# Norm stages with statistics a turn ahead of the apply, split float32 products in the blocks, masks moved to GpSimd in attention, and expert rows stored in token order

### Which function is being tuned?

```python
# layer 0
h = layernorm(x) * (1 + ca) + sa
x = x + ga * local_attention(h)     # 16 heads of 8, a band of +-64 tokens in 256
h = layernorm(x) * (1 + cb) + sb
x = x + gb * moe(h)                 # 8 experts of width 352, the best 2 per token, silu(W1 h) * (W3 h), W2
# layer 1
h = layernorm(x) * (1 + ca) + sa
x = x + ga * blocks(h)              # 8 blocks on 16 chunks of 512 tokens:
    # Q = elu(x Wq + bq) + 1;  K = elu(x Wk + bk) + 1;  value = x Wv + bv
    # KV = sum_s(K * value);  V = Q * KV / (Q * sum_s(K) + eps)
    # x = ln(gelu(V Wo + bo) + x);  x = ln(gelu(gelu(x W1 + b1) W2 + b2) + x)
h = layernorm(x) * (1 + cb) + sb
x = x + gb * (h @ w_ffn + b)        # one matrix, a low-rank product added in
```

### What was edited?

Norm stages read X without a copy, keep three sets of statistics, and VectorE applies chunk t-1 after the statistics of chunk t; the attention inputs do the same. In attention the key-side scores get no mask product: GpSimd zeroes the entries outside the band in the exponentials, and the products with the values come one round later. A row of `rows_in` carries two more numbers, its expert and its place; each expert tile is stored by four indirect transfers to `rows_out` in token order, and the mixing reads it by 16 plain loads. In the blocks the q, k, v and hidden products are each three float32r products (high x high, high x low, low x high); VectorE makes the high parts, GpSimd the low parts, and the pipeline has 7 extra steps in place of 5, with all queues in a new order.

```diff
 # norm stages, VectorE (attention inputs alike)
-            def turn(i, p, first=True, mid=True, last=True):
-                    dve.wait_ge(pe_xt, i + 1)
-                    ln_stats(nc, dve, ln[p], ps_x[p], chain, i, var, EPS_LN)
...
-                    dve.wait_ge(rstd, i + 1)
-                    ln_apply(nc, ln[p], z[:, p, :], ps_x[p]).then_inc(dve_z, 1)
+            for t in range(-1, NCH + 3):
+                if mode == LAST:
+                    at(join, t + 1)
+                at(stats, t)
+                if mode == EXPERTS_IN:
+                    at(take_rows, t - 2)
+                if mode == LAST:
+                    at(add, t - 3)
+                at(apply, t - 1)
 # attention
                 if k:
                     pe.wait_ge(act_p, R * (i - 1) + r)
-                    masked(ps_ks)
+            def keep(slot, cols, pattern, base, sign):
+                n = cols.stop - cols.start
+                return nc.gpsimd.affine_select(probs[:, slot, :, cols], probs[:, slot, :, cols], [[0, 2], [pattern, n]],
+                                               ALU.is_ge, 0.0, base=base, channel_multiplier=sign)
+            def near(i, r):
+                pool.wait_ge(act_p, R * i + r + 1)
+                pool.sem_inc(pool_go, 1)
+                keep(r % 4, slice(0, WINDOW), 1, WINDOW, -1)
+                keep(r % 4, slice(WINDOW, KEYS), -1, 0, 1)
+                keep(r % 4, slice(KEYS, KEYS + P), 1, 0, -1)
+                keep(r % 4, slice(KEYS + P, 2 * KEYS), -1, 0, 1).then_inc(pool_p, 1)
 # experts
-                        nc.gpsimd.indirect_dma_start(back[:, c % 2, which, k * P:(k + 1) * P], None, m.rows_out[:, :],
-                                                     bass.IndirectOffsetOnAxis(ap=m.place[:, which, t:t + 1], axis=0)).then_inc(gathered[c % 2], 16)
+            for j in range(NTILES):
+                done(pool, dve_to, j)
+                done(pool, dve_y, j)
+                for k in range(KT):
+                    nc.gpsimd.indirect_dma_start(m.rows_out[:, :], bass.IndirectOffsetOnAxis(ap=target[:, j % 2, k:k + 1], axis=0),
+                                                 y_rows[:, j % 2, k * P:(k + 1) * P], None).then_inc(stored[j % 2], 16)
+            for c in range(NCH):                                                  # SyncE
+                done(sp, dve_mix, c - 2, 2)
+                rows = m.rows_out[2 * c * CH:2 * (c + 1) * CH, :].rearrange("(k p w) f -> p k w f", p=P, w=2)
+                sp.dma_start(back[:, c % 2], rows).then_inc(fetched[c % 2], 16)
 # blocks, TensorE
+            def product(out, w_high, w_low, n, k, high, low):
+                slot, cols = (n // NCH) % 2, slice(k * P, (k + 1) * P)
+                nc.tensor.matmul(out, w_high[:, slot, cols], high[:, n % 2, :], start=True, stop=False)
+                nc.tensor.matmul(out, w_high[:, slot, cols], low[:, n % 2, :], start=False, stop=False)
+                return nc.tensor.matmul(out, w_low[:, slot, cols], high[:, n % 2, :], start=False, stop=True)
 # blocks, the two operands
+                nc.gpsimd.tensor_tensor(xb_low[:, n % 2, :], XB[:, chunk(n)], xb_high[:, n % 2, :].bitcast(F32), ALU.subtract).then_inc(pool_xl, 1)
+                nc.gpsimd.tensor_tensor(x1_low[:, n % 2, :], x1[:, n % 4, :], x1_high[:, n % 2, :].bitcast(F32), ALU.subtract).then_inc(pool_x1l, 1)
+                nc.vector.tensor_copy(xb_high[:, n % 2, :], XB[:, chunk(n)]).then_inc(dve_xh, 1)
+                nc.vector.tensor_copy(x1_high[:, n % 2, :], x1[:, n % 4, :]).then_inc(dve_x1h, 1)
 # blocks, ScalarE
             def step(s):
...
+                at(negative_k, s)
+                at(log_den, s - 1)
+                at(exp_k, s)
+                at(deltas, s - 1)
+                at(exp_q, s)
+                nc.scalar.preload_act_table(ACT.Gelu_apprx_tanh)
+                at(scale_2, s - 6)
+                at(gelu_2, s - 5)
+                at(gelu_h, s - 4, 0)
+                at(scale_1, s - 3)
+                at(gelu_h, s - 4, 1)
+                at(gelu_h, s - 4, 2)
+                at(gelu_h, s - 4, 3)
+                at(gelu_1, s - 1)
+                nc.scalar.preload_act_table_set("natural_log_exp_and_others")
```

More of the change, by code:

```diff
@@ L211, in run_norm_phase, with cols, done, at @@
         banks = [ctx.enter_context(nc.psum_tensor(f"n{mode}_bank{k}", [P, CH], F32)) for k in range(8)]
[L212 to L219, removed]
+        ps_x, ps_z, ps_ht, ps_gate, ps_out = banks[0:3], banks[3:5], banks[5:7], banks[7], banks[5:7]
+        z, h, y = (sb(k, [P, 2, CH]) for k in ("z", "h", "y"))
+        ln = [LnBuffers(sb, f"ln{p}") for p in range(3)]
+        pe_xt, var, rstd, dve_z, pe_zt, act_h, chain = (sem(k) for k in (
+            "pe_xt", "var", "rstd", "dve_z", "pe_zt", "act_h", "chain"))
         if mode == EXPERTS_IN:
-            dve_h = sem("dve_h")
+            pe_ht, pe_gate, dve_ht = sem("pe_ht"), sem("pe_gate"), sem("dve_ht")
         if mode == LAST:
-            x_kept, act_y, stored = sem("x_kept"), sem("act_y"), sem("stored")
+            joined, pe_ffn, act_y, dve_out, stored = (sem(k) for k in ("joined", "pe_ffn", "act_y", "dve_out", "stored"))
         block = ctx.enter_context(nc.Block())
[L226 to L234, removed]
+        def cols(c):
+            return slice(c * CH, (c + 1) * CH)
+        def done(eng, signal, n):
+            if n >= 0:
+                eng.wait_ge(signal, n + 1)
+        def at(part, c):
+            if 0 <= c < NCH:
+                part(c)
         if mode == LAST:
@@ L238, in _ @@
             def _(sp):
[L239 to L247, removed]
+                for c in range(NCH):
+                    done(sp, dve_out, c)
+                    sp.dma_start(m.out[:, cols(c)], m.X[:, cols(c)]).then_inc(stored, 16)
@@ L261, in power @@
[L261 to L278, removed]
+            for c in range(NCH):
+                done(pool, var, c)
+                nc.gpsimd.tensor_tensor(ln[c % 3].rstd[:], ln[c % 3].var[:], m.neg_half[:], ALU.pow).then_inc(rstd, 1)
@@ L305, in _, with to_tokens, to_features @@
-            if follows:
-                pe.sem_inc(pe_out, 1)
-            turns(pe, turn)
+            def to_tokens(c):
+                if mode == LAST:
+                    done(pe, joined, c)
+                done(pe, dve_z, c - 3)
+                transpose_tiles(nc, ps_x[c % 3], m.X[:, cols(c)], m.ident).then_inc(pe_xt, 1)
+            def to_features(c):
+                done(pe, dve_z, c)
+                done(pe, act_h, c - 2)
+                transpose_tiles(nc, ps_z[c % 2], z[:, c % 2, :], m.ident).then_inc(pe_zt, 1)
@@ L309, in _ @@
+            for t in range(-1, NCH + 2):
+                at(to_tokens, t + 1)
+                if mode == EXPERTS_IN:
+                    at(gate, t - 2)
+                if mode == LAST:
+                    at(feed_forward, t - 2)
+                at(to_features, t - 1)
         @block.scalar
         def _(act):
[L311 to L331, removed]
+            def scale_shift(c):
+                done(act, pe_zt, c)
+                if mode == EXPERTS_IN:
+                    done(act, pe_gate, c - 2)
+                if mode == LAST:
+                    done(act, pe_ffn, c - 2)
+                dst = m.XB[:, cols(c)] if mode == BLOCKS_IN else h[:, c % 2, :]
+                modulate(nc, m, dst, ps_z[c % 2], layer, shift, c).then_inc(act_h, 1)
@@ new lines, in gain @@
+            def gain(c):
+                done(act, pe_ffn, c)
+                done(act, dve_out, c - 2)
+                for b in range(2):
+                    s, col = slice(b * S, (b + 1) * S), slice(c * 2 + b, c * 2 + b + 1)
+                    ins = nc.scalar.activation(y[:, c % 2, s], ps_out[c % 2][:, s], ACT.Identity, bias=m.gain_bffn[:, col],
+                                               scale=m.mod[:, 1, 5, col])
+                ins.then_inc(act_y, 1)
+            for t in range(NCH + 2):
+                if mode == LAST:
+                    at(gain, t - 2)
+                at(scale_shift, t - 1)
@@ L359, in _, with join @@
-            if mode == EXPERTS_IN:
[L360 to L364, removed]
-                dve.wait_ge(pe_out, NCH + 1)
-                nc.vector.tensor_copy(m.logits[:], ps_out[0][:]).then_inc(dve_out, 1)
+            def join(c):
+                for b in range(2):
+                    s = slice(c * CH + b * S, c * CH + (b + 1) * S)
+                    ins = nc.vector.scalar_tensor_tensor(m.X[:, s], m.XB[:, s], m.mod[:, 1, 2, c * 2 + b:c * 2 + b + 1], m.X[:, s],
+                                                         ALU.mult, ALU.add)
+                ins.then_inc(joined, 1)
@@ new lines, in stats, with apply, take_rows @@
+            def stats(c):
+                done(dve, pe_xt, c)
+                done(dve, rstd, c - 3)
+                ln_stats(nc, dve, ln[c % 3], ps_x[c % 3], chain, c, var, EPS_LN)
+            def apply(c):
+                done(dve, rstd, c)
+                done(dve, pe_zt, c - 2)
```

(155 more changed lines are left out.)

439 lines of the change are left out of this document (213 added, 226 removed).

### Where does the old version spend its time?

The page is one execution under the profiler, slowest core; times in us unless marked ns, Lnnn a source line. Parts: engine busy times, 40 slices in busy tenths (PEclk is TensorE's granted clock), DMA queues, the critical chain, the costliest instruction groups (busy, mean ns, idle before and its releaser), DMA issues. The chain is left out here.

```text
span 3464.1 us, 53587 instructions
## 1 busy us (share of the span) xinstructions
PE 2834.2 (82%) x15920; PEld 1595.7 (46%) x15920; DVE 2033.5 (59%) x7279; ACT 2098.0 (61%) x3467; POOL 1251.8 (36%) x1684
## 2 busy tenths in 40 slices
PE   5799999999720499951279999999999999999954
PEld 4455555555610255530235555555555555555522
DVE  5566666666530133322467777777777777777744
ACT  2377677677100122210178888888888888888832
POOL 1000000000247200037545555555555555555521
PEclk9799999999555799975589999999999999999975
DMA  3300000000011233321000000000000000000000
GB/s 117 131 1 0 0 0 0 0 0 1 0 42 52 98 116 126 123 69 53 23 19 1 10 1 3 8 3 8 3 8 1 10 1 3 8 1 1 1 13 36
DMA packets 39331, 94.32 MB, mean 27 GB/s; under 512 B 7898, under 2 KB 9840, under 8 KB 38896
## 3 DMA queue, kind: packets, MB, share of 16 engines
q1 hardware_dynamic: 25344, 65.24, 5.5%
q0 software_dynamic: 8192, 16.79, 1.6%
q10 hardware_dynamic: 5616, 10.23, 0.8%
HBM read 59.19 MB, written 33.03 MB: 27 GB/s over the span
## 5 line engine op out<-in xcount | busy, mean ns | idle before, releaser
L1231 PE MATMUL blk_bank<-h,wb 128*128 128x512 f32 x1024 | 523.3, 593 | 0.0
L1224 PE MATMUL blk_bank<-x,wb 128*128 128x512 f32 x1024 | 523.0, 593 | 0.0
L86 DVE TENSOR_SCALAR z<-blk_bank,blk_mv,blk_rstd 128x128 f32<-128x128 f32 x1024 | 349.6, 404 | 111.4 <-POOL blk_rstd L1385 109.2
L1312 ACT ACTIVATE h<-blk_bank,wb 128x512 f32<-128x512 f32 x512 | 336.6, 686 | 98.1 <-PE blk_bank L1224 98.1
L692 ACT ACTIVATE probs<-ps_ks 128x768 f32<-128x768 f32 x256 | 207.8, 812 | 198.8 <-PE ps_ks L551 198.1
L743 DVE TENSOR_REDUCE mx<-ps_qs 128x4 f32<-128x768 f32 x256 | 244.7, 956 | 103.7 <-PE ps_qs L551 93.7
L1048 DVE TENSOR_TENSOR ex_hid<-ex_ps,ex_act_s 128x512 f32<-128x512 f32 (+1 forms) x117 | 80.7, 690 | 342.1 <-PE ex_ps L981 342.1
L1224 PEld LDWEIGHTS blk_bank<-x,wb 128*128 128x128 f32 x1024 | 184.9, 191 | 184.2 <-issue 183.5
L717 POOL COPY v_aug<-v_all 128x256 f32 (+1 forms) x32 | 12.8, 403 | 709.8 <-PE ps_pv L594 698.1
L1231 PEld LDWEIGHTS blk_bank<-h,wb 128*128 128x128 f32 x1024 | 184.7, 191 | 182.1 <-issue 180.8
L965 POOL DMA_INDIRECT ex_back<-rows_out,ex_place x128 | 120.9, 945 | 403.4 <-DMA rows_out<-ex_y_rows 362.9
(11 more groups left out here) (216 smaller groups left out, 7169.2 us busy)
## 6 DMA issues: line engine op xcount, KB each, us to landing
ex_w<-in_w_exp SPq DMA_DIRECT2D x39, 544.0 KB, 3.7
ex_x_rows<-rows_in SPq DMA_DIRECT2D x39, 256.0 KB, 3.9
rows_out<-ex_y_rows ACTq DMA_DIRECT2D x39, 256.0 KB, 2.0
rows_in<-zeros SPq DMA_DIRECT2D x19, 512.0 KB, 5.1
wb<-in_wb SPq DMA_DIRECT2D x8, 581.0 KB, 3.8
x_in<-in_x SPq DMA_DIRECT2D x16, 256.0 KB, 2.8
X<-in_x SPq DMA_DIRECT2D x16, 256.0 KB, 2.9
out<-n_out SPq DMA_DIRECT2D x16, 256.0 KB, 2.0
```

The lines of the kernel that those rows point to most:

```text
L86: ins = nc.vector.tensor_scalar(z[:, s], ps[:, s], ln.mv[:, k, 0:1], ln.rstd[:, k:k + 1], ALU.subtract, ALU.mult)
L1224: nc.tensor.matmul(ps_h[j][:], weights_b(n)[:, D + j * P:D + (j + 1) * P], x1[:, n % 3, :], start=True, stop=True).then_inc(pe_h[j], 1)
L1231: mm = nc.tensor.matmul(ps_f[:], weights_b(n)[:, D + FF + j * P:D + FF + (j + 1) * P], h[:, n % 2, j, :], start=(j == 0), stop=(j == 3))
L1312: nc.scalar.activation(h[:, n % 2, j, :], ps_h[j][:], ACT.Gelu_apprx_tanh, bias=bias_b(n, 3 + j)).then_inc(act_h[j], 1)
```

### How long did it take before?

| what | value |
|---|---|
| median of three runs | 3471.65 us |
| the profiled execution | 3466.27 us, span 3464.1 us |
| PE (TensorE) busy | 2834.2 us, 82% |
| ACT (ScalarE) busy | 2098.0 us, 61% |
| DVE (VectorE) busy | 2033.5 us, 59% |
| POOL (GpSimd) busy | 1251.8 us, 36% |
| mean granted TensorE clock | 0.899 |

### What was expected?

The prediction took TensorE to bound blocks and attention, indirect transfers the gather, and engines waiting in turn the norm stages. Its terms summed to -355 us, giving 3115 us, range 2990 to 3240.

### Faster or slower?

The kernel now needs 10.7% less time.

The changed kernel takes 3101.74 us, the median of four runs (3097.99 to 3102.75), against 3470.81 us for the kernel before in the same runs: a ratio of 0.8934, with a 95% interval of 0.8918 to 0.8949. The profiled execution after has a span of 3100.7 us, 363.4 us less than the 3464.1 us before. Busy: TensorE 2628.8 us (2834.2 before), VectorE 2156.7 (2033.5), ScalarE 2090.8 (2098.0), GpSimd 1934.5 (1251.8). The time that went is where engines waited, and on TensorE.

A forecast was written before the change was run, and what follows sets the result against it.

The forecast's parts named there:

- Rows back after the experts: After the experts, 128 indirect gathers of about 1.2 us become stores under the expert tiles, leaving 16 plain loads: -95 us.
- 16 loads of some 4 us: After the experts, the plain loads forecast to remain once the 160 us of indirect transfers become stores.
- Blocks: In the blocks, seven split products bring TensorE from 12.0 to 10.5 us a chunk; 11.2 us a chunk expected: -95 us.
- so ScalarE becomes the limit: In the blocks, TensorE at 10.5 us a chunk falls below ScalarE's 10.7 us, which then limits.
- a margin for queue waits: In the blocks, four engines near 10 us with in-order queues miss the floor, giving 11.2 us a chunk.
- two fill steps: In the blocks, two more pipeline fill steps, already counted in the forecast -95 us.
- Last norm: In the last norm stage, with the apply a turn later, VectorE alone should set the turn: -55 us.
- Norm ahead of the experts: In the norm before the experts, with the apply a turn later, VectorE alone should set the turn: -30 us.
- inputs and the norm ahead of the blocks: In the attention inputs and the norm before the blocks, the apply comes a turn later: -30 us for both together.
- VectorE alone should set the turn: In the norm stages and attention inputs, applying a turn later leaves VectorE as limit: -30, -55 and -30 us.
- Attention: In attention, TensorE is busy 18.9 of 20 us and half of the mask products go: -50 us.
- The strongest way to slower: In attention, each GpSimd selection costs over 1.2 us, making a 5 us round and about 3780 us; slower had chance 0.04.

### Why was the prediction right, and where its steps were not?

The forecast was 3115 us, and the changed kernel took 3101.74 us. The main cause of the 369 us is that in four stages the work that set the pace was made shorter or put under other work: the split products in the blocks (-114.4 us for the stage), the rows stored during the expert tiles in place of gathered after them (-111.1 us), the last norm with its statistics ahead of the apply (-56.2 us), and the key masks taken off TensorE in attention (-54.1 us). Together that is 336 of the 363.4 us between the two traces. Runs that undid or isolated one thing show this for the blocks, the rows and the masks; for the last norm it is argued from the traces. That the sum came within 14 us is in part luck: three norm and input stages gained 33 us less than forecast, and the blocks and the rows some 35 us more.

**Rows back after the experts: forecast -95 us, measured -111.1 us, and the reason was right.** The forecast said that GpSimd's issue of 128 indirect transfers, about 1.2 us each, set the stage; in the trace they start 1.26 us apart. With the gather alone replaced by plain loads of as many bytes, the kernel before fell by 121.8 us and the stage from 172.3 to 53.0 us. The 156 indirect stores that do this work now keep GpSimd busy for 0.96 us each, but they lie under the expert tiles, which did not get longer (350.0 us against 353.2). The term is 16 us too small mainly because the forecast set the 160 us of the transfers for the whole stage, which took 172.3 us with its start and its last mixing. The 64 us that it left for 16 loads of some 4 us came close to the 61.3 us measured by luck: VectorE waited only 3.0 us for loads after the first, and what is left is 11.6 us until the first rows are back and VectorE's mixing at 2.9 us a chunk, 35.9 of 40 us busy.

**Blocks: forecast -95 us, measured -114.4 us; the step that failed is "so ScalarE becomes the limit".** The forecast took three passes for three quarters of a float32 product, 0.2 us less each, and TensorE for 10.5 us a step, under ScalarE's 10.7. The passes start 0.233 us apart, so a product costs 0.70 us in place of 0.86, the seven save 1.1 us in place of 1.5, and TensorE needs 12.05 - 1.1 = 10.9 us: it stays the limit, at 797.9 of 800 us busy and a step of 11.09 us. With two of the three passes left out the step fell to 10.60 us and the time by 55.3 us, ScalarE busy for 793 of 800 us: that is the limit the forecast had put one change too early. That the forecast's 11.2 us a step lies so near is luck: it came from a margin for queue waits, and TensorE's own time filled it.

The Trainium skill, "FP8 and Floating Point Precision", section "TensorE Precision Notes", counts four passes through the array for a true float32 product. The trace agrees: a product starts 0.86 us after the one before, and 0.86 us is four passes of 0.215 us at a granted clock of 1.00. The Trainium skill, "TensorE: Matmul & The Clock Gate", section "Back-to-back issue gap", gives 518 cycles at 2.4 GHz, 216 ns, as the gap of a product of 512 columns taken by itself, and about 131 ns for one in a stream with its weight loads. Here, in such a stream, a float32 pass at 215 ns agrees with the first figure and not with the second, a split pass at 233 ns is 17 ns longer than the first, and the measurement decides.

The gain of the blocks is also two terms of opposite sign, which the forecast had only as a loss of two fill steps. With the split products put back to float32 and all the rest of the change kept, the kernel takes 3280.11 us: the split is worth 178 us, and the new order, the two more steps, the casts and the subtractions take 64.6 us of that back. Some 63 us of those are 0.49 us a step (12.54 against 12.05 us), nearly all of it one wait of TensorE for VectorE's apply; that this apply is late because a VectorE instruction before it waits out GpSimd's subtraction is argued from the trace and was not tried.

**Last norm: forecast -55 us, measured -56.2 us.** The forecast was that VectorE alone would set the turn, and it does: 55.4 of 60 us busy, 4.2 us a chunk. No run took the parts of this stage's change one by one, and its granted clock rose too, from 0.59 in a stretch before to 0.81 in one after, so how much of the gain the earlier statistics alone bring is not shown.

**Norm ahead of the experts: forecast -30 us, measured -5.5 us; inputs and the norm ahead of the blocks: forecast -30, measured -21.7 us. The step that failed is "VectorE alone should set the turn".** That holds in the norm ahead of the blocks, where VectorE's queue has nothing of a recent chunk ahead of the next apply: it gained 12.8 us and has VectorE at 37.0 of 40 us. Ahead of the experts the copy of rows stands in front of the apply and waits for TensorE, ScalarE and TensorE on the chunk applied one turn earlier. So the loop over the engines was kept, only with other links. With that copy issued behind the apply, and nothing else changed in this stage, it fell from 90.8 to 69.7 us. TensorE's clock is the second thing that the forecast left out. In the trace before, this stage ran at 0.50 with TensorE busier (14.7 of 20 us) than VectorE (12.7), so VectorE alone could not set a turn there. With the copy moved, the turn was 4.68 us at 0.50, with TensorE busy for 9.5 of 10 us, and 3.4 us at 1.00, with VectorE busy for 9.5 of 10.

The inputs gained 8.9 us, and the same move of the copy of v brought only 2.8 us more. There, too, TensorE had more to do than VectorE (27.3 against 24.9 of 40 us before the change, at a clock of 1.00). By the trace TensorE now waits each turn 0.67 us for ScalarE's scaling of the chunk and 0.19 us for ScalarE's copy of k of the chunk before, as q and k have lost their second banks. What either is worth stays open.

**Attention: forecast -50 us, measured -54.1 us.** The forecast said that TensorE was the limit and that half of the mask products would go. With the two mask products put back the kernel takes 53.2 us more. TensorE's work per round fell by 0.31 us (466 of 500 us over 177 rounds before, 446 over 192 after), but the round only by 0.22 us: TensorE now idles for 54 of 500 us, 30 of them in waits for VectorE's maxima. The strongest way to slower, selections that cost over 1.2 us each, did not come: they take 318 ns for 128 elements and 408 ns for 256, 1.45 us a round of 2.6 us.

### What carries over to other kernels?

Look for a stage in which one engine issues one slow thing after another with all others idle (here 128 indirect transfers of 1.26 us), and ask whether the same scatter can be done from the producer's side, under work that already fills the time. When an instruction is moved a turn later to take a wait out of a loop, follow the in-order queue: any instruction ahead of it that waits for a recent chunk closes the loop again. Before you say that one engine will set a stage's turn, add up the others there at the clock that the trace grants, and size a term by the time from start to start, not by durations or counts of passes.

### What did the runs show of the hardware that was not expected?

- A split (float32r) pass of 512 columns starts 0.233 us after the one before; a float32 product of 512 columns takes 0.86 us from start to start, 0.215 us a pass if it is counted as four. Both are at a granted clock of 1.00.
- A VectorE instruction with two small SBUF operands (128x2) took 186 ns on average before, 533 ns after, and 1050 ns with the float32 products back. In 125 of its 128 executions in that last kernel it started under a GpSimd subtraction of two SBUF operands (128x512) and ended with it. In the changed kernel:

```profile
2404.99 1.28 POOL L1342 TENSOR_TENSOR x_low<-x,x_high 128x512 fp32r<-128x512 f32 x1
...
2405.76 0.53 DVE L1469 SCALAR_TENSOR_TENSOR kvr<-kvsum,ks_inv 128x2 f32<-128x2 f32 x1
```

  GpSimd ends at 2406.27 us, VectorE at 2406.29. The Trainium skill, "SBUF — State Buffer", section "Who interferes with whom", says that a VectorE instruction with two SBUF inputs contends with a GpSimd instruction that reads SBUF, and that the shared ports are an exclusive lock; the traces of these two kernels agree. Under GpSimd's power of 128x4 elements, 1.0 us long, the same instruction took only 186 ns in the kernel before, so there it was not held for the whole of GpSimd's instruction.
- TensorE's granted clock changed with VectorE's order alone, with the same TensorE instructions in each turn. In the norm ahead of the experts of the changed kernel it stood at 0.50 from 815 to 835 us, with TensorE busy for 8.4 to 8.6 of 10 us, and at 0.50 to 0.66 from there on. With the copy behind the apply it stood at 0.50 over the same stretch, with TensorE busy for 9.2 to 9.5 of 10 us, then at 0.95 and 1.00 from 835 to 855 us. What brought the rise is not shown; it is one traced execution of each.
